# Probabilities times values in three bf16 products for every group of keys, with half of the low parts made on GpSimd

**Trace summary.** One profiled execution on the slowest core, in us unless ns is written; L12 is line 12 of the kernel. 1 busy time (PEld: TensorE's weight loads), 2 busy tenths in 40 slices (PEclk: granted clock), 3 DMA queues, 4 the chain that ended last, 5 costly groups with the idle time before them and its releaser, 6 DMA issues.

```text
span 2460.7 us, 40190 instructions; the slowest of 8 cores (2435.0 to 2460.7 us)
## 1 busy us (share of the span) xinstructions
PE 2318.0 (94%) x14440; PEld 997.2 (41%) x14440; DVE 1578.6 (64%) x1557; ACT 1000.5 (41%) x1270; POOL 121.6 (5%) x108
## 2 busy tenths in 40 slices
PE   4799999999999999999999999999999888999997
PEld 1344444444443444444444444434343434444443
DVE  3325566869787888755577678788788652243343
ACT  3324444456455555433444445554444232222221
POOL 0000000000000000000000000011011112020210
PEclk9899999999999999999999999999999989999999
DMA  7765364355335231252631524153322261010111
GB/s 203 206 190 190 121 224 145 108 191 182 118 98 202 94 125 44 61 180 86 215 120 44 188 95 129 52 184 121 95 91 56 65 196 69 1 69 18 52 61 43
DMA packets 181985, 291.09 MB, mean 118 GB/s; under 512 B 42912, under 2 KB 121888, under 8 KB 178720
## 3 DMA queue, kind: packets, MB, share of 16 engines
q1 hardware_dynamic: 181792, 288.52, 36.6%
HBM read 196.21 MB, written 92.27 MB: 117 GB/s over the span
## 4 chain that ended last, share of the span: by engine, by line
PE 83%; DMA 7%; issue 3%; DVE 3%; ACT 2%; POOL 1%; SPq 1%; DVEq 0%; ACTq 0%; POOLq 0%
PE S L889 14%; PE F L771 9%; PE F L772 9%; PE F L773 9%; PE O L915 8%; PE O L922 7%; PE O L771 6%; PE O L772 5%; PE O L773 5%; PE S L771 3%; PE S L773 3%; PE S L772 3%; DMA stg<-x_fullT 2%; DMA stg<-qkv_wT 2%; DMA vs_scr<-arA 1%
## 5 line engine op out<-in xcount | busy, mean ns | idle before, releaser
L1113 ACT ACTIVATE arB<-S,mneg 128x1024 f32<-128x1024 f32 (+6 forms) x640 | 583.0, 964 | 539.0 <-PE S L889 294.8
L771 PE MATMUL F<-arA 128*128 128x512 bf16 x1064 | 411.8, 387 | 52.3 <-DVE arA L1140 21.5
L889 PE MATMUL S<-arB 64*128 64x512 bf16 (+7 forms) x3840 | 410.9, 343 | 26.3 <-ACT arB L1113 24.7
L772 PE MATMUL F<-arA 128*128 128x512 bf16 x1064 | 410.4, 386 | 0.0
L773 PE MATMUL F<-arA 128*128 128x512 bf16 x1064 | 409.7, 385 | 0.0
L1231 DVE TENSOR_TENSOR wsum<-wsum,arB 128x2048 f32<-128x2048 f32 x144 | 330.5, 2295 | 4.6 <-ACT arB L1113 0.3
L1245 DVE TENSOR_TENSOR arB<-arB 128x2048 bf16<-128x2048 f32 x96 | 219.6, 2287 | 108.1 <-ACT arB L1113 108.1
L889 PEld LDWEIGHTS S<-arB 64*128 64x128 bf16 x3840 | 149.4, 94 | 302.6 <-issue 201.7
L915 PE MATMUL O<-arB 128*64 128x512 f32 (+4 forms) x1280 | 241.1, 498 | 0.0
L922 PE MATMUL O<-arB 128*64 128x512 bf16 (+3 forms) x1920 | 218.7, 362 | 4.6 <-DVE arB L1250 2.7
L1307 DVE TENSOR_TENSOR arA<-arA 128x512 bf16<-128x512 f32 x128 | 93.3, 736 | 202.2 <-ACT arA L1036 197.5
(11 more groups left out here) (114 smaller groups left out, 2203.2 us busy)
## 6 DMA issues: line engine op xcount, KB each, us to landing
arB<-ks_scr SPq DMA_DIRECT2D x80, 512.0 KB, 4.4
arB<-vs_scr SPq DMA_DIRECT2D x80, 512.0 KB, 5.6
xs_scr<-arA SPq DMA_DIRECT2D x12, 2048.0 KB, 10.5
arA<-xs_scr SPq DMA_DIRECT2D x12, 2048.0 KB, 9.5
stg<-x_fullT SPq DMA_DIRECT2D x32, 512.0 KB, 6.0
ks_scr<-arA SPq DMA_DIRECT2D x64, 256.0 KB, 2.7
vs_scr<-arA SPq DMA_DIRECT2D x64, 256.0 KB, 3.3
stg<-qkv_wT SPq DMA_DIRECT2D x24, 512.0 KB, 4.9
```

The source lines that it names most:

```text
L771: e.matmul(out, lh, rh, start=start, stop=False)
L772: e.matmul(out, lh, rl, start=False, stop=False)
L889: last = e.matmul(self.S[par][:, h, q0:512], kt[hp, a], qt[hp, b, q0:512], start=(a + b == 0), stop=(a == 1 and d < 0))
L1113: e.activation(out=self.p32[G % P_SLOTS][:, par, :, q0:512], in_=self.S[par][:, :, q0:512], func=AF.Exp, bias=self.mneg[:, u:u + 1], scale ...
```

**Starting point.**

| | us |
|---|---|
| time, median of 3 runs (2461.03 to 2725.12) | 2462.12 |
| the profiled execution's own time | 2462.21 |
| its span, core 2 (cores: 2435.0 to 2460.7) | 2460.7 |
| TensorE busy (matmuls) | 2318.0 (94%) |
| VectorE busy | 1578.6 (64%) |
| ScalarE busy | 1000.5 (41%) |
| GpSimd busy | 121.6 (5%) |
| products with V in f32, L915, x1280 | 241.1 |
| products with V in bf16, L922, x1920 | 218.7 |
| row sums on 128x2048, L1231, x144 | 330.5 |
| low parts on 128x2048, L1245, x96 | 219.6 |

**Computes.**

```python
qkv = einsum('btc,oc->bto', x, qkv_w) + qkv_b          # x: (4, 4096, 1024) f32
att = softmax(where(causal, q @ k.T / 8, -inf))        # per head
a   = (att @ v) @ out_w.T + out_b
x   = layernorm(x + a)
h   = gelu(x @ U1 @ V1 + b1)                           # rank 256, width 4096
y   = layernorm(x + h @ U2 @ V2 + b2)
```

**Patch.**

- Every group uses three bf16 products. The low part of an even group (a of a pair) is made by GpSimd, that of an odd group (b) by VectorE, each into a buffer of its own. For that one of the six K/V buffers goes.
- On TensorE the products that need the low part come third and sixth in an even group, and last in an odd one.
- All of V is split into high and low parts (before: half of its tiles were stored in f32 by ScalarE alone), so VectorE makes the low parts of 32 more tiles.
- The first norm's scaling of the rows (ln2) goes from VectorE to ScalarE, with a bias that GpSimd computes, and comes later in the order of work.
- VectorE takes the sum of group a first, then the low part of b, then the sum of b.

```diff
@@ -11,7 +11,7 @@
 
 NEG_BIG = -1.0e30
 DM, T, OWN, DFF, RANK = 1024, 4096, 2048, 4096, 256
-KV_SLOTS, Q_SLOTS, STG, OST = 6, 3, 3, 4
...
@@ -64,16 +64,12 @@
 
         return i % 2 == 1
 
-    def wide_tile(self, key):
-        return key[0] == "v" and self.wide(key[4] // 2)
-
-
     def put(self, *item):
         if item[0] == "ha":
             assert item[1] == self.ls_put, (item, self.ls[item[1]], self.ls_put)
             self.ls_put += 1
         self.items.append(item)
-        if item[0] in ("lo", "bmx", "bd2", "nc", "res", "tl") or item[0] == "ev" and self.wide_tile(item[1]):
+        if item[0] in ("lo", "bmx", "bd2", "nc", "res", "tl"):
             self.closed.add(self.bank[item[1:]])
         if item[0] == "st":
             k = self.proj_no[item[1:]]
...
@@ -271,9 +265,10 @@
         return out
 
     def norm_rows(self, ti):
+        lag = 8 if ti < 12 else 3
         self.after(2, "ln", ti)
-        self.after(3, "ln2", ti)
-        self.after(4, "x1s", ti)
+        self.after(lag, "ln2", ti)
+        self.after(lag + 1, "x1s", ti)
         if ti not in (11, 15):
             self.after(2, "al2", ti + 1)
 
...
@@ -323,20 +318,21 @@
             self.put("qk", b)
             if i == 4 * g + 2:
                 self.q_free = max(self.q_free, u + 1 + Q_SLOTS)
-            self.put("p", a)
+            self.put("pa", a)
+            self.put("s", a)
             upto = len(rest) * (n + 1) // pairs
             part = rest[done:upto]
             done = upto
             self.step()
             for k, f in enumerate(part):
                 if k == len(part) // 3:
-                    self.put("s", a)
+                    self.put("pb", b)
                 if k == 2 * len(part) // 3:
                     self.put_sum(b)
                 f()
                 self.step()
             if not part:
-                self.put("s", a)
+                self.put("pb", b)
                 self.put_sum(b)
         if stage == 7:
             self.value(gs[-2])
...
@@ -523,15 +519,15 @@
         self.kt = [cut(Bb, 8 * i, 4).rearrange("p (h t) -> p h t", h=2) for i in range(KV_SLOTS)]
         self.vt = [cut(Bb, 8 * i + 4, 4).rearrange("p (t h d) -> p t h d", h=2, t=8) for i in range(KV_SLOTS)]
         self.v32 = [cut(Bb, 8 * i + 4, 4).bitcast(F32).rearrange("p (t d) -> p t d", t=8) for i in range(KV_SLOTS)]
-        self.qt = [cut(Bb, 48 + 2 * i, 2).rearrange("p (h t) -> p h t", h=2) for i in range(Q_SLOTS)]
-        self.p32 = [cut(Bb, 54 + 8 * i, 8).bitcast(F32).rearrange("p (s h q) -> p s h q", s=2, h=2)
+        self.qt = [cut(Bb, 40 + 2 * i, 2).rearrange("p (h t) -> p h t", h=2) for i in range(Q_SLOTS)]
+        self.p32 = [cut(Bb, 46 + 8 * i, 8).bitcast(F32).rearrange("p (s h q) -> p s h q", s=2, h=2)
                     for i in range(P_SLOTS)]
-        self.ph = [cut(Bb, 54 + 8 * i, 8).rearrange("p (s h q two) -> p s h q two", s=2, h=2, two=2)[:, :, :, :, 1]
+        self.ph = [cut(Bb, 46 + 8 * i, 8).rearrange("p (s h q two) -> p s h q two", s=2, h=2, two=2)[:, :, :, :, 1]
                    for i in range(P_SLOTS)]
-        self.p32f = [cut(Bb, 54 + 8 * i, 8).bitcast(F32) for i in range(P_SLOTS)]
-        self.phf = [cut(Bb, 54 + 8 * i, 8).rearrange("p (n two) -> p n two", two=2)[:, :, 1] for i in range(P_SLOTS)]
-        self.plf = cut(Bb, 78, 4)
-        self.pl = self.plf.rearrange("p (s h q) -> p s h q", s=2, h=2)
+        self.p32f = [cut(Bb, 46 + 8 * i, 8).bitcast(F32) for i in range(P_SLOTS)]
+        self.phf = [cut(Bb, 46 + 8 * i, 8).rearrange("p (n two) -> p n two", two=2)[:, :, 1] for i in range(P_SLOTS)]
+        self.plf = [cut(Bb, 70 + 4 * i, 4) for i in range(2)]
+        self.pl = [t.rearrange("p (s h q) -> p s h q", s=2, h=2) for t in self.plf]
         self.v1 = cut(Bb, 0, 32).rearrange("p (a h t) -> p a h t", a=2, h=2)
         self.u2 = cut(Bb, 32, 32).rearrange("p (a h t) -> p a h t", a=32, h=2)
         self.v2 = cut(Bb, 64, 8).rearrange("p (a h t) -> p a h t", a=2, h=2)
...
@@ -570,10 +566,10 @@
                 self.tno[it[1]] = len(self.tno) + 1
             if it[0] in ("lo", "bmx", "bd2", "res", "tl"):
                 self.gno[it[1]] = len(self.gno) + 1
-        self.pl_no, n = [], 0
+        self.pl_no, n = [], [0, 0]
         for u, i in w.groups:
-            n += 0 if w.wide(i) else 1 if i < 4 * w.units[u][1] else 2
-            self.pl_no.append(n)
+            n[i % 2] += 1 if i < 4 * w.units[u][1] else 2
+            self.pl_no.append(n[i % 2])
         self.last_of = {}
         self.sq_before, prev = {}, None
         for it in w.items:
...
@@ -899,29 +892,29 @@
         w, s = self.w, self.s
         u, i = w.groups[G]
         g = w.units[u][1]
-        if w.wide(i):
-            e.wait_ge(s["a_exp"], 2 * G + 2)
-        else:
-            e.wait_ge(s["v_pl"], self.pl_no[G])
+        e.wait_ge(s["a_exp"], 2 * G + 2)
         if i == 0 and u >= 1:
             e.wait_ge(s["a_oc"], u)
-        for par in range(2):
+        order = [(par, a, False) for par in range(2) for a in range(2)]
+        if w.wide(i):
+            order += [(0, 0, True), (1, 0, True)]
+        else:
+            order[2:2] = [(0, 0, True)]
+            order.append((1, 0, True))
+        told = False
+        for par, a, low in order:
             cc = 2 * i + par
             slot = w.slot0[u] + cc // 8
             q0 = 64 * max(0, cc - 8 * g)
-            if w.wide(i):
-                vt, p = self.v32[slot % KV_SLOTS][:, cc % 8], self.p32[G % P_SLOTS][:, par]
-                for h in range(2):
-                    last = e.matmul(self.O[0][64 * h:64 * h + 64, q0:512], vt[:, 64 * h:64 * h + 64],
-                                    p[:, h, q0:512], start=(cc == 0), stop=(cc == 8 * g + 7))
-                continue
             vt = self.vt[slot % KV_SLOTS][:, cc % 8]
-            ph, pl = self.ph[G % P_SLOTS][:, par], self.pl[:, par]
-            for a, b in ((0, ph), (1, ph), (0, pl)):
-                for h in range(2):
-                    last = e.matmul(self.O[0][64 * h:64 * h + 64, q0:512], vt[:, a, 64 * h:64 * h + 64],
-                                    b[:, h, q0:512], start=(cc == 0 and a == 0 and b is ph),
-                                    stop=(cc == 8 * g + 7 and b is pl))
+            p = (self.pl[i % 2] if low else self.ph[G % P_SLOTS])[:, par]
+            if low and not told:
+                e.wait_ge(s["v_pl" if w.wide(i) else "g_pl"], self.pl_no[G])
+                told = True
+            for h in range(2):
+                last = e.matmul(self.O[0][64 * h:64 * h + 64, q0:512], vt[:, a, 64 * h:64 * h + 64],
+                                p[:, h, q0:512], start=(cc == 0 and a == 0 and not low),
+                                stop=(cc == 8 * g + 7 and low))
         last.then_inc(s["t_pv"], 1)
 
     def pe_ffn(self, e):
...
@@ -1019,6 +1012,11 @@
                     e.wait_ge(s["c_at"][k % 2], 16 * (k // 2))
                 e.activation(out=self.atst[k % 2][:, 0], in_=self.t32, func=AF.Identity,
                              bias=self.qkvb[:, 16 + p:17 + p], scale=1.0).then_inc(s["a_n4"], 1)
+            elif kind == "ln2":
+                e.wait_ge(s["g_ln"], k + 1)
+                x, m = self.lnx[k % 2], self.mv[:, 8 * (k % 2):8 * (k % 2) + 8]
+                e.activation(out=x, in_=x, func=AF.Identity, bias=m[:, 4:5],
+                             scale=m[:, 3:4]).then_inc(s["a_x1"], 1)
             elif kind == "th":
                 _, ti, half = k
                 e.wait_ge(s["t_bank"], self.tno[k])
...
@@ -1081,9 +1079,6 @@
         if k >= OST:
             e.wait_ge(s["c_st"][k % OST], 16 * (k // OST))
         hi = self.ost[k % OST][:, 0]
-        if w.wide_tile(key):
-            e.activation(out=self.o32[k % OST], in_=bank, func=AF.Copy, bias=0.0, scale=1.0).then_inc(s["a_ev"], 1)
-            return
         if kind == "v":
             e.activation(out=self.ov[k % OST][:, :, 0], in_=bank.rearrange("p (a d) -> p a d", a=4), func=AF.Copy, bias=0.0, scale=1.0).then_inc(s["a_ev"], 1)
             return
...
@@ -1101,8 +1096,7 @@
         if i == 0 and p % 4 == 0:
             e.wait_ge(s["v_bank"], self.gno["bd", R, g])
         if G >= P_SLOTS:
-            if self.pl_no[G - P_SLOTS]:
-                e.wait_ge(s["v_pl"], self.pl_no[G - P_SLOTS])
+            e.wait_ge(s["v_pl" if w.wide(w.groups[G - P_SLOTS][1]) else "g_pl"], self.pl_no[G - P_SLOTS])
             u0, i0 = w.groups[G - P_SLOTS]
             n = w.sums[G - P_SLOTS + (1 if i0 == 0 and w.units[u0][1] else 0)]
             e.wait_ge(s["v_sum"], n)
...
@@ -1148,8 +1142,8 @@
                 e.wait_ge(s["a_oc"], k + 1)
                 e.wait_ge(s["v_rc"], RCP * (k + 1))
                 e.tensor_tensor(self.t32, self.t32, self.s32, ALU.mult).then_inc(s["v_t32"], 1)
-            elif kind == "p":
-                self.dve_p(e, k)
+            elif kind == "pb":
+                self.low(e, k, "v_pl")
             elif kind == "s":
                 self.dve_s(e, k)
             elif kind == "n1":
```

(59 more changed lines are left out.)

**Estimate beforehand.** The prediction took TensorE to bound the stretch where the change acts. From 2462 us it added 174 us for the g = 3 and g = 2 stages, less 5 us: 2631 us, stated as 2630 us, range 2520 to 2720 us.

**After the run.** The kernel now needs 6.8% more time.

The changed kernel takes 2630.89 us (median; the runs compared lie between 2627.54 and 2631.21) against 2462.49 us before: a ratio of 1.0681, with a 95% interval of 1.0657 to 1.0706. It is slower by about 168 us.

The account below looks back on a forecast made before the run.

Parts of the forecast that it names:

- TensorE bounds the attention stages before the change: Where the change acts, TensorE sets the time: busy all of 100 us, VectorE 81 us, GpSimd none.
- Three bf16 products save TensorE 48 us: On TensorE, 0.45 us for each of 96 full wide groups, 43 us, plus perhaps 5 us for 64 shorter diagonal ones.
- GpSimd's subtraction takes 4.7 us, estimated from a 128x1024 f32 addition of 2.34 us: GpSimd gets one 128x2048 subtraction per pair of groups, estimated at 4.7 us from its 128x1024 addition of 2.34 us.
- Its time is added to VectorE's, less a small overlap: GpSimd and VectorE do not run side by side: 7.6 us plus 4.7 us per g = 3 pair, less about 0.8.
- The stage then ends when VectorE's queue does, about 335 us for g = 3: At g = 3, VectorE's 221 us plus GpSimd's 139 us, less 25 us of overlap, make 335 us.
- +60 us for each g = 3 stage, +27 us for each g = 2 stage, nothing for g = 1, 5 us gained at g = 0 and 1: Change by attention stage: two g = 3 and two g = 2 stages grow; TensorE's gain stays only at g = 0 and 1.
- The strongest way to the other side, a partial stall with a time of 2414 us: GpSimd's 4.7 us fit into the pair and TensorE's saving stands, 2414 us; no chance given for this case alone.

**Why the prediction was right, and which of its terms were off.**

The main cause of the measured outcome: a subtraction of 128x2048 on GpSimd and VectorE's sums and subtractions with two inputs in SBUF (the on-chip memory in which the exponentials lie) do not run at the same time. Whichever starts first makes the other wait until it is done. With GpSimd's subtractions cut to a few columns, and every other part of the change in place, the kernel took 2434.05 us in place of 2630.89; with only those subtractions added to the kernel before (and one K/V buffer less, to make room), and their result thrown away, it took 2662.54 us in place of 2467.64. The two differences, 197 and 195 us, agree. That they agree so closely is in part chance: the first also holds waits of TensorE for GpSimd's result (47.4 us in the changed kernel, 18.4 us with GpSimd's work cut short), and the second 98.9 us in which ScalarE waited for VectorE's sums.

The Trainium skill, "SBUF — State Buffer", section "Who interferes with whom", states this as a rule: a VectorE instruction with two SBUF inputs contends with a GpSimd instruction that reads SBUF, and the one that comes second is blocked until the first is done. The trace agrees: a sum that takes 2.28 us alone took 5.61 us when it was issued 0.14 us behind a GpSimd subtraction of 3.59 us.

Step by step:

- *TensorE bounds the attention stages before the change.* Right: it was busy 293.3 of the 299.1 us of the first stage with g = 3. A gain on TensorE was therefore real time, and a new delay on another engine too.
- *Three bf16 products save TensorE 48 us.* The mechanism was right and the size too large. With GpSimd's work cut short the kernel was faster than before by a ratio of 0.9863, which is 34 us of 2467.64 (23 to 44 us by its interval). By its profile the attention stages give 27.6 us of that. The first g = 3 stage gave 11.5 us, as forecast (24 groups at 0.45 us are 10.8 us); the last stage lost 4.1 us, because TensorE waited 18.4 us there for the short GpSimd instructions (13.6 + 4.8).
- *GpSimd's subtraction takes 4.7 us, estimated from a 128x1024 f32 addition of 2.34 us.* This term was mis-sized: the median of 96 was 3.60 us and the shortest 3.59 us. Doubling for twice the elements was not the fault: the same subtraction took 1.89 us at its shortest for 128x1024. The fault was the price of another operation, an addition of f32 and f32 into f32 (2.34 us for 128x1024), for a subtraction of f32 and bf16 into bf16.
- *Its time is added to VectorE's, less a small overlap.* Right. In the first g = 3 stage VectorE is busy 308.2 us; with GpSimd cut short, the same 178 instructions take 230.5 us. The 77.7 us between are stall. GpSimd was busy 131.6 us in that stage, its own waits included; its subtractions at their shortest lengths come to 108 us, so some 30 us of its work cost VectorE nothing, near the 25 us that the forecast let overlap.
- *The stage then ends when VectorE's queue does, about 335 us for g = 3.* Measured: 344.0 us, but of other parts. The forecast had 221 us of VectorE's own work, 114 us of stall (139 less 25) and no idle time; measured were 230.5 us, 77.7 us and 35.8 us. VectorE was idle waiting among others for exponentials (14.2 us ahead of its low part of b). The wait runs in a circle: TensorE stands still for a low part, so the next scores, their exponentials and VectorE's next operand come later. A stall 36 us too large and 36 us of idle time left out cancelled. The increase was off for one more reason: 335 us less the "some 273 us" that the forecast took for the stage before are +62 us, but the stage took 299.1 us before, so the same 335 us would have been +36 us.
- *+60 us for each g = 3 stage, +27 us for each g = 2 stage, nothing for g = 1, 5 us gained at g = 0 and 1.* Measured: +44.9 and +55.3, +37.6 and +34.5, +3.2 twice, and -2.7 and -1.0 at g = 0. The parts were off by 5 to 15 us in the dense stages, g = 3 too high and g = 2 too low, and their total of 172.3 us met the forecast of 174 us. The 5 us gained at g = 0 and 1 did not come: together these four stages grew by 2.7 us. In their place came 6.0 us outside the attention stages that the forecast did not name. That 2630 us was forecast and 2630.89 us measured is luck in this sense; the range of 2520 to 2720 us is the fair measure of what was known.
- *The strongest way to the other side, a partial stall with a time of 2414 us.* It did not happen: the stall is whole, in both directions. The 2434.05 us with GpSimd's work cut short show about what a stall of nearly nothing would have given, 20 us above that time.

Two costs the prediction did not name. First, TensorE's clock: in the first g = 3 stage the same 2147 matmuls were busy 300.3 us at a mean granted clock of 0.94, and 283.5 us at 0.99 with GpSimd cut short. That is 17 us more in one stage. The trace shows the clock at 1.2 GHz behind a gap of 5.78 us in TensorE's work; how much of the 17 us the kernel's time owes is not shown, as TensorE also stood still 43.7 us in that stage. Second, GpSimd's queue in the last stage: the low parts stand in it behind the small operations of the first norm, and TensorE waited 47.2 us there for GpSimd's low parts, up to 10.8 us at a time. When TensorE neither waited for them nor read them, that stage became 12.7 us shorter and the kernel only 8 us faster; ScalarE then waited 33.3 us for GpSimd in that stage before it could refill a buffer.

**What to carry to other kernels.**

Before work goes to an engine that looks idle, look in the trace for a place where the two engines already overlap and compare the length of one instruction there with its length alone. One such pair was enough here: in the kernel before, two sums of 128x768 on VectorE took 2.92 us beside a GpSimd addition and 1.88 us alone. If they exclude each other, the offer is not "3.6 us on a free engine" but "3.6 us in the same queue", and an operation that is slower on the second engine (3.60 against 2.28 us) makes the sum longer: here all the work on VectorE was 101 us faster than the work shared. A helper engine also needs the room that this takes: VectorE at 81% of the time of the bound stage had 19% to give, and a gap that it makes on TensorE can cost twice, as idle time and in TensorE's clock: behind the gap of 5.78 us a run of 12 score matmuls took 2.74 us in place of 1.47 us.

**What the runs showed of the hardware.**

- GpSimd's subtractions and VectorE's operations with two inputs in SBUF exclude each other, in both directions and for the whole instruction: VectorE's sum of 128x2048 has a median of 2292 ns and a longest of 5720 ns, about 2.28 + 3.60 us less the start; GpSimd's subtraction has a median of 3602 ns and a longest of 5743 ns.
- Not every VectorE instruction is hit. From the changed kernel, one line each (duration ns min/median/max):

```profile
L1216 DVE SCALAR_TENSOR_TENSOR arA<-F,qkvb,arA x64: 646/746/752, 46.9 to 1643.0; 128x512 bf16<-128x512 f32 x64
```

```profile
L1140 DVE RECIPROCAL s<-s x128: 887/939/953, 218.0 to 2107.0; 128x128 f32<-128x128 f32 x128
```

```profile
L1144 DVE TENSOR_TENSOR t<-t,s x32: 671/680/4077, 224.0 to 2108.0; 128x512 f32<-128x512 f32 x32
```

The first reads one large operand from PSUM and one from SBUF, the second a single one from SBUF. Of the 64 and the 128 instructions, 11 and 30 began while a GpSimd instruction was under way, and none is stretched. The third reads two from SBUF, and its longest is six times its median.

- One large operand in SBUF is not enough to be safe. In the kernel before, VectorE's scaling of the rows in the first norm (a tensor_scalar in f32, with one large input and two numbers per row) took 0.81 us in 7 of 16 cases and 2.75 to 2.84 us in the other 9, each time with a GpSimd addition begun before it:

```profile
L1191 DVE TENSOR_SCALAR arA<-arA,mv x16: 812/2754/2842, 1639.9 to 2042.6; 128x1024 f32<-128x1024 f32 x16
```

```profile
1639.87 2.77 DVE L1191 TENSOR_SCALAR arA<-arA,mv 128x1024 f32<-128x1024 f32 x1 [0.53 <-POOL mv L1387]
```

```profile
1639.74 2.36 POOL L1365 TENSOR_TENSOR arA<-arA,rowb 128x1024 f32<-128x1024 f32 x1
```

So what collides depends on the operation as well as on the place of its operands, and is best read from the trace for each kind of instruction. The change moved these 16 scalings to ScalarE.

- GpSimd's speed depends on more than the count of elements: for 128x1024 a subtraction of f32 and bf16 into bf16 took 1.89 us at its shortest, an addition of f32 and f32 into f32 2.34 us. Whether the types or the operation make the difference is not separated here.

```profile
213.57 1.89 POOL L1240 TENSOR_TENSOR arB<-arB 128x1024 bf16<-128x1024 f32 x1 [12.03 <-PE O L915]
```
